# Residual network of four layers on eight cores: casts, sums and stores moved, and loads from contiguous DRAM blocks

**Profiler page.** One profiled execution on the slowest core, in us unless ns is written; L12 is line 12 of the kernel. 1 busy time (PEld: TensorE's weight loads), 2 busy tenths in 40 slices (PEclk: granted clock), 3 DMA queues, 4 the chain that ended last, 5 costly groups with the idle time before them and its releaser, 6 DMA issues.

```text
span 183.3 us, 2419 instructions; the slowest of 8 cores (181.7 to 183.3 us)
## 1 busy us (share of the span) xinstructions
PE 174.7 (95%) x959; PEld 146.6 (80%) x959; DVE 71.4 (39%) x150; ACT 69.2 (38%) x129; POOL 59.9 (33%) x56
## 2 busy tenths in 40 slices
PE   7899999897989999999999999999999999999991
PEld 7744999785879999988897888888888888888870
DVE  0377668971367618685515211110011110111141
ACT  3503625646143822131298107254152722112200
POOL 2000039999500090000079705519073370000000
PEclk9999999999699999999999999999999999999999
DMA  6899997065100005100002360150600000000035
GB/s 121 202 409 186 352 303 243 5 222 156 80 0 0 5 0 173 59 0 0 0 4 79 152 229 0 20 213 0 220 9 0 4 0 0 0 0 0 0 82 147
DMA packets 4106, 16.83 MB, mean 92 GB/s; under 512 B 512, under 2 KB 1280, under 8 KB 2816
## 3 DMA queue, kind: packets, MB, share of 16 engines
q1 hardware_dynamic: 4032, 16.69, 29.5%
q10 hardware_dynamic: 64, 0.00, 0.0%
HBM read 15.64 MB, written 1.05 MB: 91 GB/s over the span
## 4 chain that ended last, share of the span: by engine, by line
PE 75%; DMA 7%; DVE 6%; POOL 6%; ACT 3%; issue 1%; DVEq 0%; SPq 0%; POOLq 0%
PE psum L446 73%; DMA merge_pack<-in_merge 4%; POOL piece_lo L414 3%; DMA piece_raw<-in_pieces 3%; DVE residual L1020 2%; DVE piece_lo L964 1%; POOL scratch L315 1%; PE psum L565 1%; DVE turned_lo L970 1%; POOL band_lo L407 1%; PE psum L546 1%; ACT merge_pack L834 1%; ACT piece_hi L830 1%; DVE piece_raw L960 1%; ACT turned_hi L779 0%
## 5 line engine op out<-in xcount | busy, mean ns | idle before, releaser
L414 POOL TENSOR_TENSOR piece_lo<-piece_raw,piece_hi 128x512 fp32r<-128x512 f32 x36 | 48.0, 1365 | 65.1 <-ACT piece_hi L830 49.4
L1180 DVE TENSOR_TENSOR hidden_lo<-scratch,hidden_hi 128x512 fp32r<-128x512 f32 x16 | 12.7, 793 | 67.3 <-ACT hidden_hi L920 67.3
L915 ACT ACTIVATE scratch<-psum,later_pack 128x512 f32<-128x512 f32 x16 | 11.0, 688 | 46.3 <-PE psum L446 46.3
L446 PE MATMUL psum<-hidden_hi,piece_hi 128*128 128x512 f32 x64 | 25.3, 395 | 0.0
L446 PE MATMUL psum<-hidden_lo,piece_hi 128*128 128x512 f32 x64 | 25.2, 394 | 0.0
L446 PE MATMUL psum<-hidden_hi,piece_lo 128*128 128x512 f32 x64 | 25.2, 394 | 0.0
L446 PE MATMUL psum<-turned_hi,piece_hi 128*128 128x512 f32 (+1 forms) x104 | 23.2, 345 | 0.0
L830 ACT CAST piece_hi<-piece_raw 128x512 fp32r<-128x512 f32 x36 | 19.7, 618 | 8.6 <-DMA piece_raw<-in_pieces 8.6
L446 PE MATMUL psum<-turned_hi,piece_lo 128*128 128x512 f32 (+1 forms) x104 | 22.8, 342 | 0.0
L446 PE MATMUL psum<-turned_lo,piece_hi 128*128 128x512 f32 (+1 forms) x104 | 22.7, 340 | 0.0
L446 PEld LDWEIGHTS psum<-turned_hi,piece_lo 128*128 128x128 f32 x104 | 17.1, 189 | 2.4
(11 more groups left out here) (144 smaller groups left out, 238.0 us busy)
## 6 DMA issues: line engine op xcount, KB each, us to landing
piece_raw<-in_pieces SPq DMA_DIRECT2D x9, 1024.0 KB, 5.7
merge_pack<-in_merge SPq DMA_DIRECT2D x2, 512.0 KB, 7.7
rows<-in_xr SPq DMA_DIRECT2D x1, 1024.0 KB, 10.5
piece_raw<-in_pieces SPq DMA_DIRECT2D x2, 512.0 KB, 12.3
residual<-in_xT SPq DMA_DIRECT2D x2, 512.0 KB, 15.3
out<-rows SPq DMA_DIRECT2D x3, 256.0 KB, 3.4
lora_pack<-in_lora SPq DMA_DIRECT2D x1, 512.0 KB, 19.2
bands<-in_bands SPq DMA_DIRECT2D x1, 384.0 KB, 15.8
```

Of the source, the lines that this page charges most:

```text
L414: last = nc.gpsimd.tensor_tensor(part["lo"], raw[:, n % RAW_SLOTS, q], part["hi"].bitcast(F32), ALU.subtract)
L446: return nc.tensor.matmul(dst, lhsT, rhs, start=start, stop=stop)
L915: nc.scalar.activation(hidden[:, f % 2], up_ps(f), ACT.Gelu_apprx_tanh, bias=later[:, LATER["interb"]][:, f:f + 1]).then_inc(gelu, 1)
L1180: nc.vector.tensor_tensor(hid["lo"][:, slot], hidden[:, f % 2], hid["hi"][:, slot].bitcast(F32), ALU.subtract).then_inc(hid_lo, 1)
```

**Starting point.**

| what | before |
|---|---|
| median of 3 runs (each) | 187.37 us (187.38, 187.37, 184.88) |
| the profiled execution's own time | 185.04 us |
| its span on the slowest core (core 7) | 183.3 us |
| spans of the cores at granted clock 1.00 (2, 4, 5, 6) | 182.4, 181.7, 182.0, 181.8 us |
| TensorE busy, share of the span | 174.7 us, 95% |
| VectorE, ScalarE, GpSimd busy | 71.4, 69.2, 59.9 us |
| granted TensorE clock from 45 to 52 us | 0.76 (1.00 in the 9 us before and the 8 us after) |
| merge0 from issue to its scaling: DMA on the chain | 7.25 us, from 1.18 us |
| rate of the loads from 9 to 15 and from 15 to 26 us | 369 and 281 GB/s |
| last two stores: issue, and time to land | 179.8 and 180.2 us; 2.6 us (median) |

**Task.**

```python
# layers 0 and 2: 1x1 channel mixing with weights chosen by attention on cond
h   = gelu(gelu(cond @ W0 + b0) @ W1 + b1)
att = softmax(h @ W2 + b2)                                  # 8 kernels
y   = einsum('boi,bih->boh', einsum('bk,koi->boi', att, weight), x) + (att @ bias_k)[:, :, None]
# layer 0:  x += y @ W.T + bias + sum of 16 scaled low-rank terms
# layer 2:  x += y @ W.T + bias + one low-rank adapter, chosen by batch
# layers 1 and 3: grouped convolution, 9 taps, 4 groups, plus context and bias
y   = conv(x, weight, pad=4, groups=4) + (cond @ c_weight.T)[:, :, None] + bias
# layer 1:  x += top-2 of 4 experts, softmax gates, each of rank 16
# layer 3:  x += gelu(y @ inter_w + inter_b) @ output_w + output_b   # 512 -> 2048 -> 512
```

**Change tried.**

- The casts of piece 2 (`up_piece(0)`) are spread between the window copies and the copies of the turned quads, and the casts of piece 3 (`down_piece(0)`) come behind `keep_conv(1)`, around `keep_feat(0)` and `exp_gates(0)`. GpSimd's low parts follow in a like order, and it waits for `gated_done` ahead of the mixing matrix.
- Quad 2 of the convolution is finished before `do_feat(0)`.
- The column sums of W2 and A2 (`do_sums`, `keep_sums`) move from layer 2 to the time of the first gates, into another PSUM place; `do_feat(1)` now waits for `sums_kept`. VectorE's bias addition waits for `spread_kept` in place of `spread_done`.
- Every load reads a DRAM block of its own, contiguous; the output is stored as `(S, P, ROWS)`, each chunk contiguous. Two of the five stores are issued by ScalarE.

```diff
...
+        def sums_ps(s):
+            return psum[:, 2, ROWS // 2 + s * SUM_W:ROWS // 2 + (s + 1) * SUM_W]
         def gatedT_ps(h):
...
             def load_piece(n):
-                sp.dma_start(raw[:, n % RAW_SLOTS].rearrange("p s f -> p (s f)"), a["pieces"][n])\
+                sp.dma_start(raw[:, n % RAW_SLOTS].rearrange("p s f -> p (s f)"), a["pieces"][n - 1])\
                     .then_inc(piece_loaded[n % RAW_SLOTS], 16)
...
             def load_first(part):
-                sp.dma_start(first[:, FIRST_PARTS[part]], a["first"][:, FIRST_PARTS[part]])\
+                sp.dma_start(first[:, FIRST_PARTS[part]], a[part])\
                     .then_inc(loaded[part], 16)
...
                 part = MERGE_PARTS[name]
-                sp.dma_start(merge[:, part], a["merge"][:, part]).then_inc(loaded[name], 16)
+                sp.dma_start(merge[:, part], a[name]).then_inc(loaded[name], 16)
             def load_x(h):
-                x = a["xT"][:, h * S * HR:(h + 1) * S * HR]
-                sp.dma_start(res[:, h * HB:(h + 1) * HB].rearrange("p b s c -> p (b s c)"), x)\
+                sp.dma_start(res[:, h * HB:(h + 1) * HB].rearrange("p b s c -> p (b s c)"), a[f"x{h}"])\
                     .then_inc(loaded[f"x{h}"], 16)
...
                 part = MIXP_PARTS[name]
-                sp.dma_start(mixp[:, part], a["mixp"][:, part]).then_inc(loaded[name], 16)
+                sp.dma_start(mixp[:, part], a[name]).then_inc(loaded[name], 16)
...
                 sp.dma_start(raw[:, W0, 2 * n:2 * n + 2].rearrange("p s f -> p (s f)"),
-                             a["pieces"][W0][:, 2 * n * D:2 * (n + 1) * D]).then_inc(w0_loaded[n], 16)
+                             a[f"w0_{n}"]).then_inc(w0_loaded[n], 16)
...
                 load_piece(n)
-            for s in range(S - 1):
+            for s in range(0, S - 1, 2):
                 sp.wait_ge(out_done, s + 1)
-                sp.dma_start(out[:, s], rows[:, s]).then_inc(out_stored, 16)
-            for h in range(HALVES):
-                sp.wait_ge(out_done, S + h)
-                sp.dma_start(out[:, S - 1, half(h)], rows[:, S - 1, half(h)]).then_inc(out_stored, 16)
+                sp.dma_start(out[s], rows[:, s]).then_inc(out_stored, 16)
+            sp.wait_ge(out_done, S)
+            sp.dma_start(out[S - 1, :, half(0)], rows[:, S - 1, half(0)]).then_inc(out_stored, 16)
             sp.wait_ge(out_stored, 16 * (S + 1))
...
-            def piece_low(n):
-                for q in range(S):
+            def piece_low(n, chunks=range(S)):
+                for q in chunks:
                     pool.wait_ge(piece_hi, S * (n - 1) + q + 1)
...
                                                    ALU.subtract)
-                last.then_inc(piece_split, 1)
+                if S - 1 in chunks:
+                    last.then_inc(piece_split, 1)
...
             small_low(A2S, *small_a2)
-            piece_low(up_piece(0))
+            a2 = later[:, LATER["A2"]].rearrange("p (s f) -> p s f", s=S)
+            link(nc_sum(a2_sum[:], a2[:, 0], a2[:, 1], ALU.add))
+            link(nc_sum(a2_sum[:], a2_sum[:], a2[:, 2], ALU.add))
+            nc_sum(a2_sum[:], a2_sum[:], a2[:, 3], ALU.add).then_inc(a2_summed, 1)
+            piece_low(up_piece(0), range(2))
             small_low(LORAS, *small_loras)
+            piece_low(up_piece(0), range(2, S))
+            pool.wait_ge(gated_done, 1)
             pool.wait_ge(agg2_ready, 1)
...
             bias_diagonal(nc.gpsimd, "lo").then_inc(diag_lo, 1)
-            a2 = later[:, LATER["A2"]].rearrange("p (s f) -> p s f", s=S)
-            link(nc_sum(a2_sum[:], a2[:, 0], a2[:, 1], ALU.add))
-            link(nc_sum(a2_sum[:], a2_sum[:], a2[:, 2], ALU.add))
-            nc_sum(a2_sum[:], a2_sum[:], a2[:, 3], ALU.add).then_inc(a2_summed, 1)
...
-            def do_sums(bank):
-                pe.wait_ge(w2_summed, 1)
-                pe.wait_ge(a2_summed, 1)
-                for s in range(S + 1):
+            def do_sums(chunks):
+                for s in chunks:
                     w = w_sum[:, s * P:(s + 1) * P] if s < S else a2_sum[:]
-                    last = product(psum[0:w.shape[1], bank, s * SUM_W:(s + 1) * SUM_W], w, ones[:, 0:SUM_W])
-                last.then_inc(sums_done, 1)
+                    last = product(sums_ps(s)[0:w.shape[1]], w, ones[:, 0:SUM_W])
+                if S in chunks:
+                    last.then_inc(sums_done, 1)
...
             do_back(0, 0)
-            do_conv(0, 2, (0,))
+            do_conv(0, 2, (0, 1))
             do_back(0, 1)
-            do_conv(0, 2, (1,))
+            do_conv(0, 2, (2,))
...
             do_feat(0)
-            do_conv(0, 2, (2,))
             do_conv(0, 3)
             do_back(0, 2)
+            pe.wait_ge(feat_kept, 1)
+            pe.wait_ge(w2_summed, 1)
+            do_sums(range(S - 1))
             do_gated_turn(0)
+            pe.wait_ge(a2_summed, 1)
+            do_sums(range(S - 1, S + 1))
             do_back(0, 3)
...
             do_delta(0)
+            pe.wait_ge(sums_kept, 1)
             do_feat(1)
...
             spread_bias2(6)
-            do_sums(4)
             pe.wait_ge(mix_ready, 2)
...
             do_z(3)
-            pe.wait_ge(sums_kept, 1)
             do_mix2(0, range(S - 1))
...
-            def keep_sums(bank):
+            def keep_sums():
                 act.wait_ge(sums_done, 1)
-                nc.scalar.copy(sums[:, 0:S], psum[:, bank, 0:S * SUM_W].rearrange("p (s f) -> p s f", s=S)[:, :, 0])
-                nc.scalar.copy(sums[0:R2, S:S + 1], psum[0:R2, bank, S * SUM_W:S * SUM_W + 1])\
-                    .then_inc(sums_kept, 1)
+                nc.scalar.copy(sums[:, 0:S], psum[:, 2, ROWS // 2:ROWS // 2 + S * SUM_W]
+                               .rearrange("p (s f) -> p s f", s=S)[:, :, 0])
+                nc.scalar.copy(sums[0:R2, S:S + 1], sums_ps(S)[0:R2, 0:1]).then_inc(sums_kept, 1)
...
             small_high("later", *small_a2)
-            piece_high(up_piece(0))
-            for q in range(T):
-                keep_win(0, q)
+            keep_win(0, 0)
+            keep_win(0, 1)
+            piece_high(up_piece(0), range(2))
+            keep_win(0, 2)
+            keep_win(0, 3)
             small_high("lora", *small_loras)
-            piece_high(down_piece(0), range(0, 1))
+            piece_high(up_piece(0), range(2, 3))
             keep_conv(0)
-            piece_high(down_piece(0), range(1, 2))
+            piece_high(up_piece(0), range(3, S))
             keep_conv(1)
-            piece_high(down_piece(0), range(2, S))
+            piece_high(down_piece(0), range(0, 2))
...
             keep_feat(0)
+            piece_high(down_piece(0), range(2, 3))
             exp_gates(0)
+            piece_high(down_piece(0), range(3, S))
             keep_conv(2)
             keep_gated(0)
+            keep_sums()
             keep_conv(3)
...
             keep_spread2(6)
-            keep_sums(4)
             split_midT(0)
...
                     piece_high(later_pieces[f])
+            act.wait_ge(out_done, 2)
+            act.dma_start(out[1], rows[:, 1]).then_inc(out_stored, 16)
+            act.wait_ge(out_done, S + 1)
+            act.dma_start(out[S - 1, :, half(1)], rows[:, S - 1, half(1)]).then_inc(out_stored, 16)
...
             dve.wait_ge(sums_kept, 1)
-            dve.wait_ge(spread_done, 1)
+            dve.wait_ge(spread_kept, 1)
             add_mixed_bias(0)
             add_mixed_bias(1)
-            dve.wait_ge(spread_kept, 1)
...
-    got["xT"] = x.transpose(2, 0, 3, 1).reshape(P, S * ROWS)
+    for h in range(HALVES):
+        got[f"x{h}"] = x[h * HB:(h + 1) * HB].transpose(2, 0, 3, 1).reshape(P, S * HR)
     return {n: np.ascontiguousarray(v) for n, v in got.items()}
...
             for n, v in maps[0].items()}
-    out = nc.dram_tensor("out", (P, S, ROWS), F32, kind="ExternalOutput").ap()
+    out = nc.dram_tensor("out", (S, P, ROWS), F32, kind="ExternalOutput").ap()
     program(nc, args, out)
     got = run_bass_kernel_spmd(nc, maps, core_ids=list(range(CORES)))
-    turned = [got.results[core]["out"].reshape(P, S, B, C) for core in range(CORES)]
-    return np.concatenate([y.transpose(2, 3, 0, 1).reshape(B, C, D) for y in turned])
+    turned = [got.results[core]["out"].reshape(S, P, B, C) for core in range(CORES)]
+    return np.concatenate([y.transpose(2, 3, 1, 0).reshape(B, C, D) for y in turned])
...
```

More of the change, by code:

```diff
@@ L1275, in shared_inputs @@
     return {"first": (f, FIRST), "mixp": pack(m, MIXP), "merge": pack(g, MERGE), "later": pack(later, LATER),
-            "lora": pack(lora, LORA), "bands": bands.reshape(P, BANDS_W), "pieces": np.stack(pieces),
+            "lora": pack(lora, LORA), "bands": bands.reshape(P, BANDS_W), "pieces": pieces,
             "starts": i["L2_ffn_lora_start_indices"]}
@@ L1286, in core_inputs @@
     ids = np.concatenate([shared["starts"], np.arange(core * B, (core + 1) * B, dtype=np.int32)])
```

(12 more changed lines are left out.)

**Forecast.** TensorE, busy for 95% of the span, was taken to set the time. Terms of 4.2, 0.3, 0.5 and 0.3 us made 5.3 us; after new waits, 4.2 us off 185.04 us gave 180.8 us, range 179.0 to 183.6 us.

**Outcome.** Change in run time: -3.1%.

| what | before | after |
|---|---|---|
| median | 186.94 us (184.88 to 187.38, 4 runs) | 180.40 us (180.26 to 180.87, 4 runs) |
| ratio | | 0.969, 95% interval 0.9605 to 0.9775 |
| the profiled execution: its time, its span | 185.04 us, 183.3 us | 180.45 us, 178.7 us |
| spans of the eight cores in it | 181.7 to 183.3 us | 177.8 to 178.7 us |
| mean granted clock of the cores in it | 0.989 to 1.00 | 1.00 on all |

The account below looks back on a forecast made before the run.

Parts of the forecast that it names:

- the terms for the two ends: Loads and stores: nothing certain from contiguous blocks, perhaps some tenths on the first merge load; 0.3 us from stores on two queues.
- The term of 4.2 us for that stretch: Feature wait to delta, between 42 and 53 us: 1.3 us of wait and 2.9 us of slow clock and small waits go.
- the estimated 5.4 us: Matmuls from the feature wait to delta, worked through at full clock: about 5.4 us instead of 8.3 us.
- only 1 us: Cores that kept full clock were only 1 us shorter, so some of the 5.3 us would be lost to new waits.
- Contiguous blocks: Loads from DRAM blocks of their own: nothing certain expected, perhaps some tenths on the first merge load.
- 0.3 us for the stores: Output stores issued on two queues: may give 0.3 us.
- The sums: Column sums moved into the wait for the gates, bias additions no longer waiting for their copy: 0.3 us at most.
- The window copies: Window copies on ScalarE come earlier: may give 0.5 us.
- The feared delay of the gates' exponential: Two later casts of piece 3 delay the exponential; only 1.3 us gained, about 186 us; no separate chance given.
- a fall of the clock in another place: Clock falls elsewhere once the row shifts; only 1.3 us gained, about 186 us; no separate chance given.
- 1.1 us was taken off for new waits: Allowance: some of the 5.3 us lost to new waits, leaving 4.2 us to take off the profiled time.

**Why the prediction was right, and where it was mis-sized.**

The forecast was 180.8 us (179.0 to 183.6); the kernel takes 180.40 us. The time is right, the sum behind it only in part: its largest term was too large, the terms for the two ends too small, and the two errors nearly cancel.

- **The main cause, as forecast.** ScalarE's program order had a cast of weight piece 3 ahead of the copies of the turned convolution. The load of that piece took 5.67 us and landed at 42.34 us, so the copies, and with them TensorE's expert features, waited (1.3 us on the slowest core), and behind the wait the granted clock fell to 0.50 for about 3 us. With only the new order of casts and low parts (and quad 2 of the convolution finished first) put into the kernel before, the time went from 186.66 to 181.76 us, 4.9 of the 6.3 us; with only that taken out of the changed kernel it went from 180.40 to 184.49 us (ten executions; the five shortest have 183.26 us). With a single cast of piece 3 put ahead of the copies again it took 181.24 us, and TensorE waited up to 1.1 us for them. Quad 2's order is no part of it: put back alone, 180.47 us. How much of the rest is GpSimd's order was not tried.
- **The term of 4.2 us for that stretch: too large.** It was 1.3 us of wait and 2.9 us of slow clock and small waits, read on the slowest core of one execution. From the start of quad 2's convolution to the first matmul of the layer's output (delta) the slowest core took 11.89 us before (41.06 to 52.95), 8.96 us with the new order alone (40.73 to 49.69) and 9.27 us after (40.27 to 49.54): a gain of 2.9 us, or 2.6 us with the sums in the stretch. Two steps were off. The wait was counted as gone in full, but quad 2's last matmuls took part of its place, so that from quad 2's start to the features only 0.7 us were gained (3.57 to 2.87 us). And from the features to delta the new order alone took 6.1 us, not the estimated 5.4 us; TensorE still stood idle for 0.42 of the 7 us from 45 to 52 us.
- **Two prices in one.** Every core paid for the old order, and some paid for the fall of the clock besides. From the first merge matmul to the last addition the profiled cores at full clock took 168.6 to 168.9 us before, the four fallen ones 169.6 to 170.2 us, and all eight 166.8 us with the new order alone. In the medians of spans the new order is worth 2.4 us on cores that keep full clock (182.1 to 179.7 us). The fall came on 48 of 144 cores before, none of 32 with the new order alone. As the metric is the slowest core, one fallen core is enough, and that happened in 17 of 18 executions. The prediction read the fall as part of one core's chain and the full-clock cores' lead of "only 1 us" (0.9 to 1.6 us in that execution) as a limit. Over 18 executions the slowest core stood 184.85 − 182.1 = 2.75 us above the full-clock median, after the change 0.45 us: 2.3 us.
- **Contiguous blocks: "nothing certain, perhaps some tenths", and 0.3 us for the stores.** These terms were too small. Layout and stores together are worth 1.4 us on full-clock cores (178.2 against 179.6 us with both put back) and 1.7 us of the time. At the start the first merge load lands earlier (its scaling starts at about 7.1 us, not 8.7 us, medians of cores), but TensorE gains only 0.57 us, since the attention layers ahead in its order then set the time. At the end 0.46 us come from the stores; layout and second queue were not tried apart.
- **The sums: "0.3 us at most" held.** Put back alone: 180.64 us, 0.24 us more, which is within the spread of the changed kernel's executions (180.26 to 180.87 us). The 1 us of matmuls moved into a wait for the gates, and part of what it left was taken by a longer wait for the copy of z.
- **The window copies: 0.5 us expected, 0.4 us found** on the profiled core (wait 0.7 to 0.3 us). The feared delay of the gates' exponential, and a fall of the clock in another place, did not come.
- **The base, and luck.** The 4.2 us were taken from the profiled execution's 185.04 us, which was among the shortest of the kernel before; against the median of 186.94 us the gain is 6.5 us, more than the forecast's terms give. Between the two profiled executions (185.04 and 180.45 us) the slowest core's span fell by 4.6 us: 0.4 us up to the window copies, 0.4 us at them, 2.6 us from quad 2 to delta, 0.5 us from delta to the last addition and 0.7 us behind its start. So the forecast's 4.2 us came close because the terms summed to 5.3 us with the large one 1.3 to 1.6 us too big, 1.1 us was taken off for new waits, and the 1.1 us at the two ends was mostly missing. That these cancel is luck.

The medians add up too. On full-clock cores: casts 2.4 + layout and stores 1.4 + a remainder of 0.1 = 3.9 us (182.1 to 178.2 us). With the 2.3 us of the slowest core's lag that is 6.2 us, the fall of its span from 184.85 to 178.65 us.

The clock's two levels agree with the Trainium skill, page "TensorE: Matmul & The Clock Gate", section "Part 1: The HAM clock gate", whose table has two states of TensorE, 1.2 and 2.4 GHz: the rows show 0.50 and 1.00. The same page's section "HAM oscillation — how this bites in real kernels" tells of waits for DMA after which the next matmuls run at the low level. The trace agrees in kind, with waits of 1.0 to 1.4 us ahead of the fall on the four fallen cores of the kernel before, though two cores with waits of 1.1 and 1.3 us kept full clock.

**What to carry to other kernels.**

An engine that serves both the critical chain and a stream of loads should do the chain's small copies first: a cast that waits for a load in flight holds up everything behind it in program order. When a kernel runs on eight cores, read the clock and span of every core over several executions, because a short idle stretch that makes the clock fall on one core in three is paid almost every time by the maximum. Look for layout gains at the two ends of the span, where nothing hides a load or a store.

**What was not expected of the hardware.**

- Nearly equal waits had unequal results. In the kernel before, cores 3 and 4 both waited 1.3 us for the turned copies; core 3 fell to 0.50 at about 46.4 us, core 4 stayed at 1.00. With the old order put back into the changed kernel, a core with 1.8 us of wait kept its clock and one with 2.0 us fell as the wait ended and stayed low for over 6 us. What tells them apart stays open; nothing was run for it.
- The loads that were contiguous already kept their time (5.67 us for piece 3 before, 5.96 us on a core with the new layout and the old casts), while the first 512 KB of the merge pack, whose 4 KB rows lay 8 KB apart, were scaled about 1.6 us earlier from a block of their own. The pack ahead of it on the queue shows no such gain: 2.9 to 4.0 us from issue to landing on the cores profiled with the new layout, 3.0 to 3.7 us on those with the old.
- In the profiled execution of the changed kernel all eight cores ran at 97% TensorE busy and a granted clock of 1.00 throughout.
